# Local attention in a three-block recurrent kernel: projection chunks, attention units and output products of both batches run in one stage a layer

**Trace summary.** The page is one execution under the profiler, slowest core; times in us unless marked ns, Lnnn a source line. Parts: engine busy times, 40 slices in busy tenths (PEclk is TensorE's granted clock), DMA queues, the critical chain, the costliest instruction groups (busy, mean ns, idle before and its releaser), DMA issues.

```text
span 1313.9 us, 23339 instructions; the slowest of 8 cores (1293.7 to 1313.9 us)
## 1 busy us (share of the span) xinstructions
PE 981.2 (75%) x9186; PEld 524.4 (40%) x9198; DVE 757.2 (58%) x1509; ACT 578.3 (44%) x1384; POOL 239.4 (18%) x254
## 2 busy tenths in 40 slices
PE   5577986768767994894896497998875555687986
PEld 2334552355354333633532262322344442462333
DVE  2743312955855485584545466767569963466731
ACT  3323341655564355564544404667430004334675
POOL 2110121901800072081003001224100004000010
PEclk8778778979979998997997677999875567896998
DMA  3587210430440035034040250100000003120000
GB/s 100 129 183 176 74 51 19 106 84 1 113 102 1 0 92 120 5 80 109 2 155 0 55 115 1 26 19 28 8 1 2 2 1 143 38 71 1 17 19 13
DMA packets 45597, 74.37 MB, mean 57 GB/s; under 512 B 13743, under 2 KB 18008, under 8 KB 44720
## 3 DMA queue, kind: packets, MB, share of 16 engines
q1 hardware_dynamic: 43984, 72.65, 21.3%
q10 hardware_dynamic: 1504, 0.23, 0.1%
HBM read 36.06 MB, written 11.72 MB: 36 GB/s over the span
## 4 chain that ended last, share of the span: by engine, by line
PE 46%; DVE 18%; SPq 14%; ACT 8%; issue 6%; DMA 5%; ACTq 2%; POOL 1%; PEld 0%; PEldq 0%; DVEq 0%
SPq L693 10%; PE psum L954 5%; PE psum L917 4%; DVE m_part L1849 3%; PE psum L884 3%; DVE arena L1996 2%; PE psum L1091 2%; DMA arena<-arena 2%; PE psum L774 2%; ACT arena L1494 2%; PE psum L789 2%; PE psum L1107 2%; PE psum L1115 2%; PE psum L1109 2%; PE psum L757 2%
## 5 line engine op out<-in xcount | busy, mean ns | idle before, releaser
L1494 ACT ACTIVATE arena<-psum 128x512 f32<-128x512 f32 (+1 forms) x352 | 185.2, 584 | 141.6 <-PE psum L917 61.2
L1849 DVE TENSOR_REDUCE m_part<-psum 128x2 f32<-128x1024 f32 (+1 forms) x128 | 147.1, 1184 | 48.6 <-PE psum L884 35.3
L2436 POOL TENSOR_TENSOR arena<-arena 128x512 f32<-128x512 f32 x64 | 108.0, 1704 | 257.8 <-DVE arena L1996 257.4
L1412 ACT ACTIVATE arena<-psum,arena 128x128 f32<-128x128 f32 x256 | 91.5, 438 | 27.0 <-DVE arena L1802 27.0
L917 PE MATMUL psum<-arena 128*128 128x256 bf16 (+3 forms) x436 | 92.5, 308 | 13.3 <-issue 6.8
L1996 DVE SCALAR_TENSOR_TENSOR arena<-psum,arena 128x512 f32<-128x512 f32 x128 | 86.9, 744 | 15.8 <-ACT arena L1578 13.1
L757 PE MATMUL psum<-arena 64*64 64x128 f32 x1024 | 47.5, 338 | 54.4 <-DMA arena<-arena 37.8
L954 PE MATMUL psum<-arena 128*32 128x256 f32 (+3 forms) x896 | 76.4, 446 | 9.6 <-POOL arena L2411 4.6
L1799 DVE TENSOR_REDUCE arena<-psum 128x8 f32<-128x1024 f32 x32 | 39.2, 1224 | 64.3 <-PE psum L761 63.7
L722 POOL TENSOR_TENSOR arena<-arena 128x1024 f32<-128x1024 f32 (+1 forms) x13 | 20.7, 1602 | 302.2 <-DMA arena<-dens 302.2
L884 PE MATMUL psum<-arena 24*128 24x512 bf16 (+4 forms) x320 | 59.3, 387 | 19.7 <-DVE m_part L1849 6.0
(11 more groups left out here) (284 smaller groups left out, 1884.6 us busy)
## 6 DMA issues: line engine op xcount, KB each, us to landing
arena<-arena SPq DMA_DIRECT2D x256, 64.0 KB, 2.0
arena<-parts SPq DMA_DIRECT2D x48, 192.0 KB, 7.5
arena<-arena SPq DMA_DIRECT2D x60, 128.0 KB, 2.4
arena<-dens SPq DMA_DIRECT2D x10, 512.0 KB
arena<-in_f_w SPq DMA_DIRECT2D x2, 2048.0 KB
parts<-arena SPq DMA_DIRECT2D x5, 576.0 KB, 4.5
arena<-in_f_tab SPq DMA_DIRECT2D x1, 2048.0 KB
parts<-arena SPq DMA_DIRECT2D x10, 192.0 KB, 4.1
```

What stands on the lines that cost most here:

```text
L1412: act.activation(BF.P[:, u % 4, r, g, :], score_ring[u % 2][:, r * BL + g * P:r * BL + (g + 1) * P], ACT.Exp, bias=BF.low[:, u, r, g:g + 1 ...
L1494: act.activation(B.PT[:, n % 8, 0:cols], bank[a.logit_banks[n % len(a.logit_banks)]][:, 0:cols], ACT.Exp, scale=a.scale) \
L1849: dve.tensor_reduce(row[:, h0:h1 + 1:h1 - h0], score_ring[r % 2].rearrange("p (r x) -> p r x", r=2)[:, :, 0:x1 - x0], AX_X, ALU.max).then_ ...
L2436: pool.tensor_tensor(by_cos[:, i % 2, half], by_cos[:, i % 2, half], by_sin[:, i % 2, half], op).then_inc(e["sum"].sem, 1)
```

**Timings so far.**

| | us |
|---|---|
| median of 3 runs (lowest to highest) | 1314.73 (1311.56 to 1323.49) |
| profiled execution, its own time | 1315.65 |
| span of the profiled core (core 2, the slowest) | 1313.9 |
| spans of the 8 cores | 1293.7 to 1313.9 |

**Computes.**

```python
def _layer(x, wqkv, qs, ksc, wo, lg, lb, w1, b1, w2, b2):
    h = shift_token(x)
    q, k, v = jnp.split(h @ wqkv, 3, axis=-1)
    ...                                       # 8 heads of 64
    q = l2norm(q) * qs
    k = l2norm(k) * ksc
    q, k = rotary_xpos(q, k)                  # (rotate halves, times cos, sin and a scale)
    o = local_attention(q, k, v)              # windows of 64: own and previous window, softmax
    x = x + o @ wo
    ...                                       # shift, layer norm, gated GELU MLP, added to x
    return x
for l in range(DEPTH):
    x = _layer(x, wqkv[l], ...)
```

**Modification.** The three stages of each batch become one stage a layer. There are now 16 chunks and 16 units a layer, both batches one after the other. Six chunks (`LEAD`) are done ahead, and the projection of the seventh; each of the next ten steps then does the rest of one chunk, the start of the next, and one unit; six more steps do the last units alone. Every fourth step has the output product of a finished block of 512 tokens. To live side by side, a chunk after the sixth uses PSUM banks 6 and 7 alone, a unit uses bank 4 for its transposes and its sum of values and bank 5 for the other transposes and the output product, the staging buffers go from four to two, and the products with the sines have one buffer in place of two. Q, K, V and V_back are of the size of one batch still, so the second batch's rows wait until the first batch's have been read. The order within a unit changes too: its transposes and its sum of values come one step after its scores, where before the sum came two after.

```diff
-CHUNKS = 2 * 2 * SB
+CHUNKS = 2 * 2 * BLOCKS
+LEAD = 6
...
+def chunk_banks(i):
+    return (2 * (i % 2), 2 * (i % 2) + 1, 4 + i % 2, 6 + i % 2) if i < LEAD else (6, 7, 6, 7)
+
+
+def chunk_moves(i):
+    return sum(8 + 1 + ((k + 1) % QT > 0) for k in range(i % 4, i + 1, 4))
+
...
 for _l in range(DEPTH):
-    for _b in range(BATCH):
-        STAGES += [f"f0_prep{_l}{_b}", f"f0_att{_l}{_b}", f"f0_out{_l}{_b}"]
-    STAGES += [f"f0_mlp{_l}"]
+    STAGES += [f"f0_att{_l}", f"f0_mlp{_l}"]
...
-        staged = c.f32(4 * 2 * BL).rearrange("p (s h t) -> p s h t", s=4, h=2)
-        c = Carver(BF.work_at)
-        squares, by_cos, by_sin = (c.f32(2 * 2 * BL).rearrange("p (s h t) -> p s h t", s=2, h=2) for _ in range(3))
-        inverse = c.f32(2 * BL).rearrange("p (s t) -> p s t", s=2)
+        staged, by_cos = (c.f32(2 * 2 * BL).rearrange("p (s h t) -> p s h t", s=2, h=2) for _ in range(2))
+        by_sin = c.f32(2 * BL).rearrange("p (h t) -> p h t", h=2)
+        squares = BF.spent[:, 0:4].rearrange("p (s h) t -> p s h t", s=2)
+        inverse = BF.spent[:, 4:6]
         hid, gel = BF.spent[:, 0:3], BF.spent[:, 3:6]
...
+                p, e = FP[l], FA[l]
+                for i in range(CHUNKS):
+                    x, four, n = chunk(i)
+                    sp.wait_ge(*p["out"](i + 1))
+                    if n >= SB:
+                        sp.wait_ge(*e["scored"](4 * (n - 1) + 1))
+                    for h in range(4):
+                        for half in range(2):
+                            row = 64 * (h % 2) + 32 * half
+                            sp.dma_start((BF.Q, BF.K)[x][row:row + 32, 2 * four + h // 2, blk(n % SB)], staged[32 * h:32 * h + 32, i % 2, half, :]) \
+                              .then_inc(p[f"moved{i % 4}"].sem, 16)
+                    sp.wait_ge(*e["vset"](i + 1))
+                    if i >= QT:
+                        sp.wait_ge(*e["summed"](i - QT + 2))
+                    sp.dma_start(BF.V_back[0:HALF, i % QT, :], BF.V[0:HALF, i % QT, :]).then_inc(p[f"moved{i % 4}"].sem, 16)
+                    if (i + 1) % QT:
+                        sp.dma_start(BF.V_back[HALF:P, i % QT + 1, :], BF.V[HALF:P, i % QT, :]).then_inc(p[f"moved{i % 4}"].sem, 16)
...
+                def proj(i):
+                    x, four, n = chunk(i)
+                    b0, b1, _, _ = chunk_banks(i)
+                    if i % QT == 0:
+                        pe.wait_ge(*FS[l]["h"](3 * (i // QT + 1)))
+                    if i >= LEAD:
+                        pe.wait_ge(*p["log"](i))
+                        pe.wait_ge(*e["vset"](i))
+                    elif i >= 2:
+                        pe.wait_ge(*p["product"](4 * (i - 1)))
+                        pe.wait_ge(*p["sq"](i - 1))
+                    for half, b in enumerate((b0, b1)):
+                        pe.matmul(bank[b], R[f"f0_qk{l}"][:, 2 * x + half, four * P:(four + 1) * P], hT[:, blk(n)],
+                                  start=True, stop=True).then_inc(p["proj"].sem, 1)
...
+                def norms(i):
+                    at = chunk_banks(i)[2]
+                    pe.wait_ge(*p["sq"](i + 1))
+                    if i >= LEAD:
+                        pe.wait_ge(*p["product"](4 * (i + 1)))
+                    elif i >= 2:
+                        pe.wait_ge(*p["log"](i - 1))
...
+                def values(i):
+                    if i >= LEAD:
+                        pe.wait_ge(*p["product"](4 * (i + 1)))
+                        pe.wait_ge(*p["sq"](i + 1))
+                    elif i >= 2:
+                        pe.wait_ge(*e["vset"](i - 1))
+                    pe.matmul(bank[chunk_banks(i)[3]], hT[:, i * P:(i + 1) * P], R[f"f0_wv{l}"], start=True, stop=True).then_inc(e["vmm"].sem, 1)
...
+                def scores(n):
+                    u = n % QT
+                    if n % 4 == 0:
                         for k in range(4):
-                            pe.wait_ge(*FP[l, b][f"moved{k}"](16 * 8 * (n + 1)))
-                    if u >= 2:
-                        pe.wait_ge(*e["probs"](8 * (u - 1)))
-                    dst = score_ring[u % 2]
+                            pe.wait_ge(*p[f"moved{k}"](16 * chunk_moves(n + k)))
+                    if n >= 2:
+                        pe.wait_ge(*e["probs"](8 * (n - 1)))
+                    else:
+                        pe.wait_ge(*p["product"](4 * (LEAD - 1 + n)))
+                        pe.wait_ge(*p["sq"](LEAD - 1 + n))
...
+                def turn(n):
+                    pe.wait_ge(*e["even"](n + 1))
+                    pe.wait_ge(*(e["taken"](n) if n else p["log"](LEAD)))
+                    if n >= 5 and n % 4 == 1:
+                        pe.wait_ge(*FO[l]["y"](n // 4))
...
+                def weigh(n):
+                    u = n % QT
+                    pe.wait_ge(*e["first"](n + 1))
+                    pe.wait_ge(*e["second"](n + 1))
...
+                def out(n):
+                    pe.wait_ge(*e["taken"](4 * (n + 1)))
+                    for g in range(4):
+                        mm = pe.matmul(bank[5], R[f"f0_wo{l}"][:, g, :], BF.o[:, g, blk(n % SB)], start=(g == 0), stop=(g == 3))
+                    mm.then_inc(FO[l]["o"].sem, 1)
+
+                weights_in(pe, f"f0{l}_first" if l else "f00")
+                for i in range(LEAD):
+                    proj(i)
+                    if i >= 1:
+                        norms(i - 1)
+                    values(i)
+                norms(LEAD - 1)
+                proj(LEAD)
                 scores(0)
                 scores(1)
-                for u in range(QT):
-                    if u >= 1 and u + 1 < QT:
+                weights_in(pe, f"f0{l}")
+                for u in range(1, TILES + 1):
+                    i = LEAD + u
+                    if i <= CHUNKS:
+                        norms(i - 1)
+                        values(i - 1)
+                    turn(u - 1)
+                    if i < CHUNKS:
+                        proj(i)
+                    if u + 1 < TILES:
                         scores(u + 1)
-                    if u >= 1:
-                        turn(u - 1)
-                    if u >= 2:
-                        weigh(u - 2)
-                turn(QT - 1)
-                weigh(QT - 2)
-                weigh(QT - 1)
+                    weigh(u - 1)
+                    if u >= 5 and u % 4 == 1:
+                        out(u // 4 - 1)
+                out(BLOCKS - 1)
...
+                windowed(l)
+                barrier(pe, f"f0_att{l}")
...
+                for i in range(LEAD):
+                    square(i)
+                    if i >= 1:
+                        inverse_norm(i - 1)
+                    value_set(i)
+                inverse_norm(LEAD - 1)
+                square(LEAD)
+                exponentials(0)
+                for u in range(1, TILES + 1):
+                    i = LEAD + u
+                    if i <= CHUNKS:
+                        inverse_norm(i - 1)
+                        value_set(i - 1)
+                    moved(u - 1)
+                    if i < CHUNKS:
+                        square(i)
+                    if u < TILES:
+                        exponentials(u)
+                    take(u - 1)
...
+                def products(i):
+                    x, four, n = chunk(i)
+                    b0, b1, _, _ = chunk_banks(i)
+                    cos, sin = (R["f0_tab"][:, 2 * x + k, blk(n % SB)] for k in range(2))
+                    dve.wait_ge(*p["proj"](2 * i + 2))
+                    dve.wait_ge(*p["sq"](i + 1))
+                    if i >= 2:
+                        dve.wait_ge(*p["out"](i - 1))
+                    if i >= 1:
+                        dve.wait_ge(*p["sum"](2 * i))
+                    for into, half, b, table in ((by_cos[:, i % 2, 0], 0, b0, cos), (by_sin[:, 0], 1, b1, sin),
+                                                 (by_cos[:, i % 2, 1], 1, b1, cos), (by_sin[:, 1], 0, b0, sin)):
+                        dve.scalar_tensor_tensor(out=into, in0=bank[b], scalar=V[:, 2 * x + half:2 * x + half + 1],
+                                                 in1=table, op0=ALU.mult, op1=ALU.mult).then_inc(p["product"].sem, 1)
+
+
+                def scale_out(i):
+                    dve.wait_ge(*p["sum"](2 * i + 2))
+                    dve.wait_ge(*p["inv"](i + 1))
+                    if i >= 2:
+                        dve.wait_ge(*p[f"moved{(i - 2) % 4}"](16 * chunk_moves(i - 2)))
+                    dve.scalar_tensor_tensor(out=staged[:, i % 2], in0=inverse[:, i % 2].unsqueeze(1).broadcast_to((P, 2, BL)), scalar=1e12,
...
+                weights_in(dve, f"f0{l}")
+                for i in range(LEAD):
+                    products(i)
+                    if i >= 1:
+                        scale_out(i - 1)
+                scale_out(LEAD - 1)
+                products(LEAD)
+                maxima(0)
+                maxima(1)
+                for u in range(1, TILES + 1):
+                    i = LEAD + u
```

(109 more changed lines are left out.)

157 lines of the change are left out of this document (42 added, 115 removed).

**Outcome.** The edit cost 0.9% of the run time.

The changed kernel took 1329.26 us (median of 14 runs, 1319.32 to 1385.29), the kernel before 1318.22 us on the same chips (median of 14, 1311.56 to 1372.74). The ratio is 1.009, with a 95% interval of 1.0066 to 1.0115: it became slower by 0.9%, where 1294 us had been forecast. The times given here are medians of all runs, while the ratios leave out the runs in which the cores of a die had a lower granted clock and took some per cent longer.

A forecast was written before the change was run, and what follows sets the result against it. SyncE's DMA issues were taken to bound a batch's first stretch, and a ring over engines the merged steps. 53 + 81 + 37 + 5 + 6 gave about 182 us a layer, 21 less for two: 1294 us, between 1275 and 1316.

The forecast's parts named there:

- the price of the last six units of a layer: Units with no chunk beside them, at a layer's end: 6.2 us each, 37 us in all.
- the sum: One layer's attention after the change: 53 + 81 + 37 + 5 + 6, about 182 us, 10.5 less than before.
- the DMA issues bound the projection stage: First stretch of a batch, 63.2 us: SyncE's issues bound it, about 6.3 us a chunk; the change puts units there.
- a shared step is a ring over engines: Nine steps with chunk and unit: products, maxima, even, turning, copy, projection, squares; 9.6 us each, about 80 to 85.
- the 2 us that the prediction added for one: Output product in three steps: waits for a take behind the exponentials, PE and DVE waiting too; 2 us each.
- the last six units go round in about 6.2 us each: Layer's last units, no chunk beside them: round of exponentials, even, turning and copy, 6.2 us each against 3.2 before.
- the last sum and output product take 7 us: End of a layer, after the last units: 7 us, entered in the layer's total as 5.
- the first step ends at 53 us: Start of a layer: six-chunk lead, some 41 us until the first maxima, 53 until the first step has ended.
- the kernel before gave 3.2 us a unit: Unit stretch of a batch before the change: 25.2 us divided by 8 units, 3.2 us each.
- The way to the other side: Ring 11.5 us a step, last units 7; layer 204, kernel 1337 us; slower by over 1% had chance 0.08.

**Why the prediction was wrong.**

The prediction gave 1294 us, 1.6% faster, from 182 us a layer; a layer took 199.6 us and the kernel 1329.26, 0.9% slower than before. The steps that failed are the price of the last six units of a layer (37 us, they took 45.1) and that of its end (5 us in the sum, it took 13.6). Going by its steps (products are VectorE's four multiplications of a chunk, even its division of a unit's exponentials by their sums, turning the unit's transposes on TensorE):

- **That the DMA issues bound the projection stage and the change frees the layer of them: right.** With 6 issues a chunk in place of 10 the kernel before fell by 39 us and the changed kernel by only 8.3. In the chain of waits the issues fell from 14% to 4% of the span.
- **That a shared step is a ring over engines of about 9.6 us: right in size.** Steps took 9.5 and 9.96 us in turns, and 11.3 with an output product in it, close to the 2 us that the prediction added for one. Eight steps took 79.5 us, and 3.4 us more passed to the first even of the last units. Nine steps of 9.6 us are 86, and the sum had 81, so that this part came out within 2 us in part by luck. The members named were right in part. The prediction had products, maxima, even, turning, projection, squares. That ring is on the chain in the steps after a chunk of k. In those after a chunk of q it is the chunk's own ring on PSUM banks 6 and 7: the trace of the changed kernel has products end at 285.3, norms at 287.4, logarithm, exponential and the copy of the values at 289.3, projection at 291.4, squares at 292.5, and the next products at once. With the maxima moved out of the first ring the steps after q stayed at 9.96 us and the kernel took 1322.89 us, at most some 6 less, where 1.4 us a step would have made 25. Put alone into the kernel before, the two banks made a chunk 10.2 to 12.3 us long and the kernel 1504 us, where it had taken 1321.
- **That the last six units go round in about 6.2 us each: right for the round** (6.07 us, three times), **wrong as 37 us for the six.** They took 45.1 us from even to even, because the rows of the last chunk came some 4 us late for the first unit that needs them, an output product of 3.65 us stood in one round (2 us were given for it), and the turning of one unit took 1.97 us and not 1.09, at a granted clock of 0.50.
- **That the last sum and output product take 7 us, of which the sum has 5: wrong.** From the last even to the end passed 13.6 us. Two output products had taken 7.1 us in the kernel before, so one is 3.6, and at the granted clock of 0.57 that TensorE had after its waits the last one took 6.38.
- **That the first step ends at 53 us: 5 us short.** It ended at 58.1. The first issue came 13.0 us after the start of the layer's first projection and not some 10, as in the kernel before (9.7): the first projections took 3.6 us and not 1.95, and the products of the second chunk waited 1.5 us for GpSimd's adds, as there is one buffer for the products with the sines. From there the issues paced the lead as forecast. The first step took 14.0 us, with TensorE at 0.87 of its clock, and not 12.
- **That the kernel before gave 3.2 us a unit: a misreading with no part in the sum, but with one in the judgement.** The stretch of 25.2 us held the rest of a batch's units, not all eight; the first began 39 us into the batch, beside the issues. The kernel before already overlapped part of what the change sets out to overlap, and less was to be won than the three stages' names suggest. A unit there goes round in 3.5 to 3.9 us.

The sum missed by 17.6 us a layer: 5.1 in the lead and first step, 6.1 in the rounds of the last units and 8.6 at the end, less 2.2 in the shared steps with the output products counted in. For two layers that is the 35 us between 1294 and 1329. The way to the other side that the prediction named (steps of 11.5 us, last units of 7, 1337 us) is close in time and not in cause: the steps did not grow to 11.5, while the last units, at 7.5 us on average, did about as it says.

**The main cause of the measured outcome** is the order of the last units, together with the sharing of bank 4 that comes with it. A unit is turned, copied, summed and taken in one step, so the engines hand it round one after another, and when no chunk is left to fill the gaps six units cost 62 us with what ends the layer. With those six units put back into the order of before, where a unit is turned one step and summed two steps behind its scores, with its sum in another bank, and nothing else touched ahead of them, the stretch took 45.5 us, the layer 183.3, and the kernel 1297.36 us, by its ratio 1.9% faster than before (1.2 to 2.5%) and not 0.9% slower. The order of the changed kernel's units, put alone into the kernel before, made that slower by 56 us: a unit went round in 6.07 us there, as in the changed kernel, and not in 3.5 to 3.9. So the merging of the stages does bring a gain of about 9 us a layer, and the order chosen for it costs 16.6. How much of the 16.6 is the order and how much the one bank for transposes and sums is not shown apart.

Why the merging brings no more is shown less fully. Two things cap it: the chunk's ring on two banks, which kept a step at 9.2 to 10 us when the maxima were moved, and the fact that the kernel before already hid its first units. The issues themselves are worth more than the merging: with 6 issues a chunk in place of 10 the kernel before took 1277.05 us, less than the merged kernel in either order, though that edit mixes the heads of a pair in Q and K and is a measure of the issues only. How long a step would be with four banks for the chunks, or how fast the lead with a second buffer for the sines, was not tried.

On GpSimd: even took 1.23 us in its place of the changed kernel. With the maxima moved behind it, it stood directly behind the products, beside GpSimd's adds, and took 2.17. The Trainium skill, "SBUF — State Buffer", section "SBUF: two separate sides", says that VectorE operations with two SBUF inputs and GpSimd operations that read SBUF use a shared pair of ports, held for a whole instruction by whichever starts first. By that rule even waits for the add under way. The trace agrees: in that run two adds ran from 282.72 to 285.31, even started at 284.21 and took 0.94 us more, which is less than one add (1.3 us); where no add ran beside it, at 316.34, it took 1.23.

**What to carry to other kernels.**

When two stages are merged, price the work that is left over at both ends in the order that it will have there, and give it back its deep pipeline when the other stage's work has run out: here the same six units cost 62 us in the order of the shared steps and 45 in their own. Before a stretch is divided by the number of its units, look in the timeline where the first of them starts; program order without waits can have put some of them under the stage before. And when buffers or PSUM banks are given up to let two jobs run side by side, follow the ring that each job has left by itself, since a shared step cannot be shorter than that ring.

**What the runs showed of the hardware that was not expected.**

TensorE's clock changed the length of a ring. The chunk's ring on two banks took 10.2 to 12.3 us alone, at a granted clock of 0.77 with TensorE busy 57% of the time, but 9.96 us with a unit's work added to every round, at a clock of 1.00 with TensorE busy 85%. With more work on the engine the same chain was shorter: a round after a chunk of q took 11.5 us alone, and its norms 3.5 us of that against 2.0. In the other direction, the last output product took 6.38 us after a stretch of waits in the changed kernel (granted clock 0.57, with TensorE busy 3.7 of the 6.6 us ahead of it), 3.65 in the shared steps, and 3.72 at a clock of 1.00 at the end of the kernel that had its last six units in the order of before:

```profile
405.22 3.72 PE psum L863 x8
```

So waits of TensorE had a second price here, paid by the matmuls behind them, and at least 2.7 of the 16.6 us that the old order gave back are of this kind.
